# Two-layer graph attention: layer 2's weights transposed by quadrant loads and VectorE instead of by TensorE

## The edit

W[1] is read from HBM a second time, in four loads of 32 partitions each, into `moved[:, 1]`. The four quadrants of W's columns are put on the four groups of 32 partitions, in pieces of 32 floats, so that a transpose within 32x32 blocks gives the whole transpose. VectorE does this in place, one instruction for each half, between its copies of y. The eight transposes on TensorE, the two score banks that they used and the wait of the queries are gone. The rounding on ScalarE and the rest on VectorE now read the SBUF buffer and stand after projection 3. The first move of probabilities into `moved[:, 1]` waits for them.

```diff
--- before.py
+++ after.py
@@ -43,6 +43,7 @@
     adj_dram = adj.rearrange("(t p) n -> t p n", p=P)
     out_dram = out.rearrange("(t p) d -> t p d", p=P)
     w_dram = W.rearrange("l (k p) c -> l p k c", p=P)
+    w1_dram = W[1].rearrange("(n r) (j q c) -> q r j n c", r=BLK, q=A, c=BLK)
 
     with ExitStack() as ctx:
         def sb(name, shape, dt=F32):
@@ -101,6 +102,8 @@
         wa_hi_ready = sem("wa_hi_ready")
         wa_split = sem("wa_split")
         wT_ready = sem("wT_ready")
+        w1_quads_loaded = sem("w1_quads_loaded")
+        w1_blocks_ready = sem("w1_blocks_ready")
         wT_hi_ready = sem("wT_hi_ready")
         wT_split = sem("wT_split")
         m_ready = sem("m_ready")
@@ -151,8 +154,10 @@
         def wT(l, h):
             return (a[:, 2 * l + h, :].rearrange("p (m k) -> p m k", m=K) for a in (probsT_hi, probsT_lo))
 
-        def wT_bank(l, h):
-            return pv[:, h, :] if l == 0 else scores[:, 2 + h, :]
+
+
+        def wT_raw(l, h):
+            return pv[:, h, :] if l == 0 else moved[:, 1, 2 + h, :]
 
         m_bank = [scores[:, 0, :], tp[:, 0, :]]
 
@@ -205,6 +210,8 @@
                     sp.wait_ge(masked, C * g + c + 1)
                     if c == 0 and not (isinstance(s, int) and g < 2):
                         sp.wait_ge(probsT_ready, C * (g - 1))
+                    if c == 0 and isinstance(s, int) and g == 1:
+                        sp.wait_ge(wT_split, 2 * L)
                     for a in range(A - 1):
                         sp.dma_start(moved[c * BLK:(c + 1) * BLK, b, a, :],
                                      probs[a * BLK:(a + 1) * BLK, c * BANK:(c + 1) * BANK]
@@ -221,8 +228,11 @@
             load_x(3)
             load_w(1)
             load_adj(0, 0)
+            for q in range(A):
+                sp.dma_start(moved[q * BLK:(q + 1) * BLK, 1, 0:2, :].rearrange("r h (m n c) -> r (h m) n c", m=K, c=BLK),
+                             w1_dram[q]).then_inc(w1_quads_loaded, 16)
             load_adj(1, 1)
-            sp.wait_ge(wT_ready, 4)
+            sp.wait_ge(wT_ready, 2)
             sp.wait_ge(wa_split, L)
             for l in range(L):
                 last = l == L - 1
@@ -357,9 +367,12 @@
         @block.scalar
         def _(act):
             def wT_round(l, h):
-                act.wait_ge(wT_ready, 2 * l + h + 1)
+                if l == 0:
+                    act.wait_ge(wT_ready, h + 1)
+                else:
+                    act.wait_ge(w1_blocks_ready, h + 1)
                 hi, _ = wT(l, h)
-                nc.scalar.copy(hi, by_k(wT_bank(l, h))).then_inc(wT_hi_ready, 1)
+                nc.scalar.copy(hi, by_k(wT_raw(l, h))).then_inc(wT_hi_ready, 1)
 
             def m_round(l):
                 act.wait_ge(m_ready, l + 1)
@@ -438,8 +451,10 @@
                 if not (isinstance(s, int) and g < 2):
                     act.wait_ge(probsT_ready, C * (g - 1))
                 if isinstance(s, int) and g == 0:
-                    act.wait_ge(wT_ready, 2 * L)
+                    act.wait_ge(wT_ready, 2)
                     act.wait_ge(wa_split, L)
+                if isinstance(s, int) and g == 1:
+                    act.wait_ge(wT_split, 2 * L)
                 for c in range(C):
                     act.wait_ge(masked, C * g + c + 1)
                     act.dma_start(moved[c * BLK:(c + 1) * BLK, b, a, :],
@@ -476,8 +491,6 @@
             keys_round(0, 4)
             keys_round(0, 5)
             wh_round(0, 2)
-            wT_round(1, 0)
-            wT_round(1, 1)
             keys_round(0, 6)
             keys_round(0, 7)
             store_y(0, 1)
@@ -487,6 +500,9 @@
                 last = l == L - 1
                 round_y(l, 0, 0)
                 wh_round(l, 3)
+                if l == 0:
+                    wT_round(1, 0)
+                    wT_round(1, 1)
                 step(l, 0, 0, values=False, finishing=False)
                 wh_round(l, 4)
                 wh_round(l, 5)
@@ -532,10 +548,14 @@
 
         @block.vector
         def _(dve):
+            def transpose_w1(h):
+                dve.wait_ge(w1_quads_loaded, 16 * A)
+                nc.vector.transpose(wT_raw(1, h), moved[:, 1, h, :]).then_inc(w1_blocks_ready, 1)
+
             def wT_rest(l, h):
                 dve.wait_ge(wT_hi_ready, 2 * l + h + 1)
                 hi, lo = wT(l, h)
-                nc.vector.tensor_tensor(lo, by_k(wT_bank(l, h)), hi.bitcast(F32),
+                nc.vector.tensor_tensor(lo, by_k(wT_raw(l, h)), hi.bitcast(F32),
                                         ALU.subtract).then_inc(wT_split, 1)
 
             def m_rest(l):
@@ -709,16 +729,19 @@
             keys_rest(0, 4)
             keys_rest(0, 5)
             wh_rest(0, 2)
-            wT_rest(1, 0)
-            wT_rest(1, 1)
             keys_rest(0, 6)
             keys_rest(0, 7)
             store_y(0, 1)
+            transpose_w1(0)
             store_y(0, 2)
+            transpose_w1(1)
             store_y(0, 3)
             for l in range(L):
                 last = l == L - 1
                 wh_rest(l, 3)
+                if l == 0:
+                    wT_rest(1, 0)
+                    wT_rest(1, 1)
                 step(l, 0, 0, values=False, finishing=False)
                 wh_rest(l, 4)
                 wh_rest(l, 5)
@@ -789,7 +812,7 @@
                 for h in range(2):
                     for m in range(K):
                         for k in range(K):
-                            mm = nc.tensor.transpose(wT_bank(l, h)[:, m * D + k * P:m * D + (k + 1) * P],
+                            mm = nc.tensor.transpose(wT_raw(l, h)[:, m * D + k * P:m * D + (k + 1) * P],
                                                      w_raw[:, l, k, h * D + m * P:h * D + (m + 1) * P], ident[:])
                     mm.then_inc(wT_ready, 1)
 
@@ -845,8 +868,6 @@
             def queries(l, n):
                 pe.wait_ge(keys_split, l * U + 2 * n + 2)
                 pe.wait_ge(m_split, l + 1)
-                if l == 0 and n == 1:
-                    pe.wait_ge(wT_split, 2 * L)
                 if l > 0 and n < 2:
                     pe.wait_ge(masked, C * l * T)
                 if n >= 2:
@@ -941,7 +962,6 @@
             transpose_x(0, 4)
             transpose_x(0, 5)
             project(0, 2)
-            transpose_w(1)
             transpose_x(0, 6)
             transpose_x(0, 7)
             queries(0, 1)
```

## What the kernel has to compute

```python
# x: 2048 x 256, adj: 2048 x 2048 (0 or 1), W: 2 x 256 x 512, all float32
def layer(x, W, adj):
    Wh, Ws = split(x @ W, 2, axis=-1)
    a = softmax(Wh @ Ws.T, axis=-1) * adj
    return leaky_relu(a @ Wh + x, 0.01)

out = layernorm(x + layer(layer(x, W[0], adj), W[1], adj))
```

## Baseline

| what | value |
|---|---|
| time, median of 3 runs | 433.69 us |
| profiled execution | 432.91 us, span 431.1 us |
| TensorE matmul busy | 419.5 us (97%) |
| VectorE busy | 330.6 us (77%) |
| ScalarE busy | 213.9 us (50%) |
| GpSimd busy | 236.8 us (55%) |
| chain that ended last, TensorE's share | 86% |
| one 128x512 block transpose on VectorE (L607) | 678 ns |
| granted TensorE clock | 0.997 of full speed |

### Profiler output for the unedited kernel

How to read it: one execution, slowest core, us unless ns; L and a number is a source line. 1 busy time by engine, 2 the same in 40 slices (tenths; PEclk the granted TensorE clock), 3 DMA queues, 4 the chain that set the end, 5 groups by cost and what they waited for, 6 DMA issues and landing times.

```text
span 431.1 us, 8132 instructions
## 1 busy us (share of the span) xinstructions
PE 419.5 (97%) x2234; PEld 360.3 (84%) x2234; DVE 330.6 (77%) x626; ACT 213.9 (50%) x507; POOL 236.8 (55%) x273
## 2 busy tenths in 40 slices
PE   8999999999999999999999989999999999999994
PEld 7888888888888888888788878888888888888894
DVE  2635798888888887888555569898888888888965
ACT  4523466545454545445433345564655555555550
POOL 2100157656565656565551005787777777777672
PEclk9999999999999999999999999999999999999998
DMA  8402767676666666665500067675866676767401
GB/s 285 203 0 52 204 192 206 197 197 187 198 187 196 187 198 188 190 193 180 173 2 0 17 194 206 191 223 157 248 197 207 192 209 185 212 178 217 145 12 39
DMA packets 33399, 71.62 MB, mean 166 GB/s; under 512 B 8800, under 2 KB 12896, under 8 KB 29280
## 3 DMA queue, kind: packets, MB, share of 16 engines
q1 hardware_dynamic: 27424, 63.20, 48.9%
q10 hardware_dynamic: 5952, 8.13, 7.2%
HBM read 36.70 MB, written 2.10 MB: 90 GB/s over the span
## 4 chain that ended last, share of the span: by engine, by line
PE 86%; DVE 6%; POOL 3%; ACT 2%; issue 1%; ACTq 0%; POOLq 0%; DVEq 0%
PE pv L913 25%; PE pv L923 13%; PE scores L881 13%; PE scores L882 13%; PE scores L883 13%; PE scores L859 2%; PE scores L861 2%; PE scores L860 2%; DVE bank_max L568 2%; ACT scores L432 2%; POOL probsT_lo L276 2%; DVE probs L590 1%; PE tp L821 1%; PE pv L841 1%; PE pv L840 1%
## 5 line engine op out<-in xcount | busy, mean ns | idle before, releaser
L276 POOL TENSOR_TENSOR probsT_lo<-probsT,probsT_hi 128x512 fp32r<-128x512 f32 x124 | 161.2, 1327 | 5.8 <-ACT probsT_hi L414 5.8
L913 PE MATMUL pv<-wh,probsT_hi 128*128 128x512 f32 x496 | 135.0, 394 | 0.3 <-ACT probsT_hi L414 0.3
L432 ACT ACTIVATE scores<-scores,neg_max 128x512 f32<-128x512 f32 x128 | 84.4, 660 | 95.3 <-DVE neg_max L573 95.3
L271 POOL TENSOR_TENSOR yT_lo<-yT,yT_hi 128x256 fp32r<-128x256 f32 x32 | 23.8, 743 | 143.7 <-ACT yT_hi L395 143.7
L881 PE MATMUL scores<-keys_hi,yT_hi 128*128 128x512 f32 x256 | 100.0, 391 | 2.1 <-DVE probs L590 2.1
L568 DVE TENSOR_REDUCE bank_max<-scores 128x1 f32<-128x512 f32 x128 | 86.7, 687 | 19.7 <-PE scores L883 19.5
L590 DVE TENSOR_TENSOR probs<-scores,adj_sb 128x512 f32<-128x512 f32 x128 | 82.6, 685 | 24.3 <-ACT scores L432 23.6
L883 PE MATMUL scores<-keys_hi,yT_lo 128*128 128x512 f32 x256 | 100.1, 391 | 0.0
L882 PE MATMUL scores<-keys_lo,yT_hi 128*128 128x512 f32 x256 | 100.1, 391 | 0.0
L913 PEld LDWEIGHTS pv<-wh,probsT_hi 128*128 128x128 f32 x496 | 86.6, 189 | 13.4 <-issue 0.5
L923 PEld LDWEIGHTS pv<-wh,probsT_lo 128*128 128x128 f32 x512 | 77.9, 189 | 11.6 <-POOL probsT_lo L276 1.4
(11 more groups left out here) (85 smaller groups left out, 369.8 us busy)
## 6 DMA issues: line engine op xcount, KB each, us to landing
adj_sb<-in_adj_dram SPq DMA_DIRECT2D x32, 1024.0 KB, 5.2
moved<-probs SPq DMA_DIRECT2D x372, 64.0 KB, 2.0
moved<-probs ACTq DMA_DIRECT2D x124, 64.0 KB, 2.7
out_dram<-normed SPq DMA_DIRECT2D x16, 128.0 KB, 4.9
moved<-in_L_gnn_W_stack_dram SPq DMA_DIRECT2D x2, 512.0 KB, 6.1
x_all<-in_x_dram SPq DMA_DIRECT2D x2, 512.0 KB, 5.3
x_all<-in_x_dram SPq DMA_DIRECT2D x1, 768.0 KB, 7.5
x_all<-in_x_dram SPq DMA_DIRECT2D x1, 256.0 KB, 2.9
```

The source lines that it names most:

```text
L271: nc.gpsimd.tensor_tensor(yT_lo[:, b, :, :], yT[:, s, :, :], yT_hi[:, b, :, :].bitcast(F32), ALU.subtract).then_inc(yT_split, 1)
L276: nc.gpsimd.tensor_tensor(probsT_lo[:, j, :], probsT[:, j, :], probsT_hi[:, j, :].bitcast(F32), ALU.subtract).then_inc(probsT_split, 1)
L432: nc.scalar.activation(scores[:, c, :], scores[:, c, :], ACT.Exp, bias=neg_max[:, b:b + 1], accum_out=bank_sum[:, b, c:c + 1]).then_inc(ex ...
L913: nc.tensor.matmul(pv[:, b, :], hi, wh[:, m, :], start=first and i == 0, stop=False)
```

## Measured

The kernel needs nearly the same time, 0.32% less.

The kernel after takes 432.08 us (median of 8 runs, 431.32 to 433.16) and the kernel before, run beside it, 433.47 us (median of 8). The ratio is 0.9968 with a 95% interval of 0.9955 to 0.9980: 1.4 us faster (0.9 to 2.0 us).

The account below looks back on a forecast made before the run. The prediction took TensorE, busy 97% of the span, to bound the kernel; removing transposes and the wait gave 433.69 - 1.9 = 431.8 us, with the added VectorE work and load fitting into idle time; range 431.0 to 433.3 us.

Parts of the forecast that it names:

- The sum at the query product: On TensorE before the query product: 0.87 us of transposes plus the rest of the gap go, starting it 1.97 us earlier.
- VectorE's added work: Two 32x32-block transposes on VectorE, 0.68 us each, fit between copies of y, where it idles about 2 us at a time.
- the moved subtractions: Two VectorE subtractions, 1.28 us together, move after the fourth projection; their backlog is gone before the fourth score bank.
- the second load of the weights: On the DMA queues: 4096 pieces of 128 bytes add 8 to 15 us, landing between 23 and 30 us.
- The 30 to 60 ns put on a small packet: Estimated time per 128-byte piece of the new load, set against about 83 ns for nearest packets averaging 1.4 KB.
- the way to a slower kernel that was named: Pieces take 100 ns or more, load lands after 39 us, VectorE stands 13 us, kernel about 443 us; slower 0.10.
- the 1.97 us (rounded to 1.9): The query product's earlier start, 21.23 to about 19.26 us, taken off the whole kernel time as 1.9 us.

## Review

### Why the prediction was right in direction and size, and what it missed

**The main cause.** The kernel is 1.4 us faster (ratio 0.9968, 0.9955 to 0.9980) because TensorE, which sets the pace, no longer makes eight transposes ahead of the second query product and no longer waits there for VectorE: that product starts at 19.15 us instead of 21.23 us, and the first scores at 28.86 us instead of 30.95 us. Of these 2.1 us, 0.7 us are given back at the first moves of probabilities. These moves are DMA transfers that ScalarE and SyncE issue, and a 16 KB block of TensorE's program came to arrive among them. With 24 instructions added on TensorE ahead of that place, which only wait for events long past, the block came earlier and the kernel took 431.06 us beside 433.45 us, ratio 0.9948 (0.9934 to 0.9961): 2.2 us, the gain of the front in full. With the same 24 behind that place it took 432.27 us.

**The sum at the query product was right.** It was 0.87 us of transposes and the rest of a gap, 1.97 us together; 2.08 us were measured. The larger part is the wait. With the eight transposes kept, but put in two score banks that are free at that time, the kernel took 432.02 us beside 433.16 us (ratio 0.9974, 0.9964 to 0.9984): 1.1 us for the wait alone. Taking the transposes away as well brought another 0.9 us at the front, but in the whole time the two kernels can't be told apart (ratios 0.9974 and 0.9968, with overlapping intervals).

**VectorE's added work was free, as forecast.** The two block transposes (0.70 us each) lie between copies of y with 1.41 us of idle time still ahead of the next copy, and the moved subtractions were made up by the third bank of the first tile.

**The load was forecast too late, without effect on the sum.** The prediction held the second load of the weights, 4096 pieces of 128 bytes, to last 8 to 15 us behind the end of the other loads near 16 us and to land between 23 and 30 us (16 us and these terms give 24 to 31 us). Two steps failed. The 30 to 60 ns put on a small packet were too much: between 17 and 18 us the 16 engines passed 966 of them, 16 / 966 us or 17 ns each, and from 14 to 15 us 1307, or 12 ns each. And the pieces didn't start near 16 us but at 13 us, as their loads are issued ahead of the second adjacency tile; all had landed by 18.7 us. The bytes are still slow in this form, 122 GB/s between 17 and 18 us against about 420 GB/s for the large loads at 12 us before the change. The Trainium skill ("DMA: Bandwidth & Descriptors", section "Specifications") gives 512 B as the least size for full rate. The trace agrees in that these pieces of 128 bytes stay under the rate of the large loads; no run tries a size between. The load added alone left the time as it was (433.12 us beside 433.16 us, ratio 0.9995, 0.9987 to 1.0004), and the change without it took 431.64 us, ratio 0.9966, the same as with it. So the way to a slower kernel that was named, VectorE standing in front of a late load, did not come about.

**The step that was missed is what lies between the first scores and the end.** The prediction carried the 1.97 us (rounded to 1.9) from the query product to the end unchanged. Behind the first tile of scores the path leaves TensorE for a while: masking on VectorE, four move issues on ScalarE, then the rounding of the values on ScalarE, their rest on VectorE, the maxima of the second tile, and its masking, for which the third tile's scores wait. TensorE waited 0.43 us there before and 1.13 us after. The 0.7 us are in the move issues: from masking to rounding 1.00 us before, 1.71 us after.

The cause is a 16 KB block of TensorE's program. TensorE has sixteen instructions fewer (a matmul and a weight load for each transpose), and the block arrived at 38.0 us, among the first moves, instead of at 36.1 us, ahead of them. Adding 24 instructions to TensorE ahead of that place brought the block to 34.0 us, masking to rounding back to 1.01 us and the wait back to 0.44 us. The same 24 put behind that place left the block among the moves (39.0 us), masking to rounding at 2.11 us, the wait at 1.54 us, and the kernel at 432.27 us (ratio 0.9973). Changing nothing in TensorE's program, but rounding the values on ScalarE before the moves are issued, takes the path around the slow issues: no wait is left at the third tile, and the kernel took 430.24 us beside 433.16 us (ratio 0.9931, 0.9916 to 0.9946).

Why one packet on a DMA queue holds up the issues of two others was not tried and stays open; the runs show that the block's arrival and the slow issues come and go together. That the block moves 1.9 us later on the clock while all else moves 2.1 us earlier fits with its request coming to stand behind TensorE's wait for the first mask (which ends at 37.0 us), but no run shows the request itself. Two things in the eight profiles speak for it. Counted from the first scores, the block arrives after 5.1 to 5.2 us in the four where it is early and after 9.1 to 9.4 us in the four where it is late, with nothing between. And in these last four it comes 1.0 to 1.2 us after the first quarter of the masking has ended.

### What to carry to other kernels

When an engine that sets the pace waits for a helper, look first at which buffer the helper holds: here another pair of banks alone was worth 1.1 us, beside 1.4 us for the whole change, with no new load and no new work. A gain at the front arrives at the end only if the path stays on the engine that was relieved, so follow the chain through the next places where that engine waits, however short the wait is (0.43 us here). An instruction that the path doesn't need, a DMA issue above all, should stand behind the work on which the next tile waits: two roundings moved ahead of four issues gave about 1.6 us on top of the change, about as much as the change itself. And a few instructions more or fewer on one engine can move a block of its program into another engine's transfers, so a small difference between two kernels isn't always that of the edit: look at the queues of the kind "instruction" too.

### What the hardware showed that was not expected

- A change of 16 instructions in TensorE's program moved a 16 KB instruction block on queue 8 from 36.1 to 38.0 us, and the two queues' issues that met it took longer: ScalarE's second issue 1.56 us instead of 0.85 us, and SyncE made 9 issues in 6.33 us where it made 10 in 6.28 us with the block ahead of the moves. The DMA engines moved almost nothing for 0.6 us behind it.
- Seven profiles agree on it. In the four with the block ahead of the moves it is 0.98 to 1.02 us from masking to rounding; in the three with the block among them, 1.68, 1.71 and 2.11 us. (The kernel with the roundings put first has another order and is not counted.)
- Loads in pieces of 128 bytes took 12 to 17 ns a piece on each of 16 engines, against the 30 to 60 ns estimated from the nearest packets.
- 24 instructions on TensorE that only wait for events long past, added between matmuls of 512 columns, cost under 0.1 us: the first scores start at 28.93 us with them and at 28.86 us without.
